# Norm columns as 64 equal ones, the gates in one product, and a new order around both norms of a transformer block

## The edit

`ada_columns` multiplies with 64 equal columns (`silu_same`, written by one more DVE copy) and loses its interleaved `keep_warm`; the counts of `keep_warm` become 16, 1 and 5. ACT splits the weights of units 4 to 6 after it has taken unit 0. Both gates come from one product 512 wide at step 3. Scores use 64 rows in place of 48 (the other 16 are ones in K and zeros in Q, or zeros). Four score banks from step 10 on (before: 12). The second norm's factors are computed after `NRM`, not before. At step 3, two maxima follow the scores at once.

```diff
@@ -81,7 +81,7 @@
     for s in range(STEPS):
         g, kt = divmod(s, TT)
         order.append(("scores", s))
-        maxima(min(issued[0] + 1, MAXIMA_BY[min(s, len(MAXIMA_BY) - 1)]))
+        maxima(min(issued[0] + (2 if s == 3 else 1), MAXIMA_BY[min(s, len(MAXIMA_BY) - 1)]))
         if s >= 2 and s % 2 == 0:
             order += [("values", s - 2), ("values", s - 1)]
         if kt == 2 and g < G - 1:
@@ -109,14 +109,16 @@
 PRELUDE = (*project(0), ("rows", 0), *project(1), ("rows", 1), *project(2), *project(3), 1, ("rows", 2), 1,
            ("rows", 3), *project(K_MID), *project(Q_MID), ("v", 0), ("v", 1), 2, *project(KQ_LAST), ("place",),
            ("place_rows",), ("max_turn", 0), 1)
-BESIDE = {0: (("take", KQ_LAST), ("v", 2)), 1: (("v", 3),), 3: (("gate", 0),), 7: (("gate", 1),)}
+BESIDE = {0: (("take", KQ_LAST), ("v", 2)), 1: (("v", 3),), 3: (("gates",),)}
 MAXIMA_BY = (7, 8, 8, 10, 11, 12, 12, 14, 15, 16)
 ORDER = attention_order()
 
 
-LATE_STEP = G * QT * PAIRS - TT
-
-WARM_INPUTS, WARM_NORM1, WARM_NORM2 = 15, 5, 3
+LATE_STEP = 10
+
+WARM_INPUTS, WARM_NORM1, WARM_NORM2 = 16, 1, 5
+
+SAME = 64
 
 
 def head_of(g, e, pair):
@@ -156,7 +158,7 @@
         w1, w2, wada = sb("w1", [P, KT, MLP]), sb("w2", [P, FT, C]), sb("wada", [P, KT, 6 * C])
         ident = sb("ident", [P, P])
         tnh, silu = sb("tnh", [P, KT]), sb("silu", [P, KT])
-        silu_wide = sb("silu_wide", [P, KT, P])
+        silu_wide, silu_same = sb("silu_wide", [P, KT, P]), sb("silu_same", [P, KT, SAME])
 
         g_whole, b_whole = sb("g_whole", [P, UNITS]), sb("b_whole", [P, UNITS])
         g_high, b_high = sb("g_high", [P, UNITS]), sb("b_high", [P, UNITS])
@@ -188,7 +190,8 @@
         OS = sb("OS", [P, 2, NQ])
         rden = sb("rden", [P, QT, GH])
         AQ, AT = sb("AQ", [P, QT, C]), sb("AT", [P, KT, NQ])
-        gate1, gate2 = sb("gate1", [P, C]), sb("gate2", [P, C])
+        gates = sb("gates", [P, 2, C])
+        gate1, gate2 = gates[:, 0, :], gates[:, 1, :]
         gbias1, gbias2 = sb("gbias1", [P, C]), sb("gbias2", [P, C])
         wpg = sb("wpg", [P, KT, C])
 
@@ -350,14 +353,13 @@
 
         @block.tensor
         def _(pe):
-            def ada_columns(bank, first, part, warm_bank=None):
+            def ada_columns(bank, first, part):
 
                 for c in range(part * KT, (part + 1) * KT):
                     for k in range(KT):
-                        if warm_bank is not None:
-                            keep_warm(1, warm_bank)
-                        mm = pe.matmul(bank[:, c:c + 1], wada[:, k, first * C + c * P:first * C + (c + 1) * P],
-                                       silu[:, k:k + 1], start=(k == 0), stop=(k == KT - 1))
+                        mm = pe.matmul(bank[:, c * SAME:(c + 1) * SAME],
+                                       wada[:, k, first * C + c * P:first * C + (c + 1) * P],
+                                       silu_same[:, k, :], start=(k == 0), stop=(k == KT - 1))
                 return mm
 
             def projection(k, t):
@@ -488,19 +490,18 @@
                         pe.wait_ge(full_ready[KQ_LAST], 1)
                         pe.wait_ge(high_ready[KQ_LAST], 1)
                     values_of(t)
-                if stage == "gate":
-
-                    m = a[0]
+                if stage == "gates":
+
                     pe.wait_ge(silu_ready, 2)
                     pe.wait_ge(ada_rest_in, 16)
-                    pe.wait_ge(max_copied, m + 2)
-                    c0 = (G_MLP if m else G_MSA) * C
-                    products(W[:, 0:C], lambda k: silu_wide[:, k, :],
-                             lambda k: wada[:, k, c0:c0 + C]).then_inc(gate_done, 1)
+                    pe.wait_ge(max_copied, 2)
+                    of_both = wada[:, :, :].rearrange("p k (s c) -> p k s c", c=C)[:, :, G_MSA:G_MLP + 1:G_MLP - G_MSA, :]
+                    products(W[:, :].rearrange("p (s c) -> p s c", s=2), lambda k: silu_wide[:, k, :],
+                             lambda k: of_both[:, k, :, :]).then_inc(gate_done, 1)
                 if stage == "ada":
 
                     for part in range(2):
-                        mm = ada_columns(ADA2_BANK, SH_MLP, part, MX[3])
+                        mm = ada_columns(ADA2_BANK, SH_MLP, part)
                     mm.then_inc(ada_done, 1)
                 if stage == "max_turn":
                     g = a[0]
@@ -532,8 +533,8 @@
                         for pair in range(PAIRS):
                             bank = score_bank(u)[:, pair * NQ:(pair + 1) * NQ]
                             half = slice(P // 2 * e, P // 2 * (e + 1))
-                            pe.matmul(bank, k_rows(g, e, pair, SPLIT_ROWS)[:, kt * P:(kt + 1) * P],
-                                      q_rows(g, e, pair, SPLIT_ROWS), start=True, stop=False)
+                            pe.matmul(bank, k_rows(g, e, pair, HALF_ROWS)[:, kt * P:(kt + 1) * P],
+                                      q_rows(g, e, pair, HALF_ROWS), start=True, stop=False)
                             mm = pe.matmul(bank, select[half, pair, :], MR[half, g % 2, :], start=False, stop=True)
                         mm.then_inc(scored, 1)
                 if stage == "values":
@@ -561,7 +562,7 @@
                     if g == 0:
                         pe.wait_ge(gate_raw, 1)
                     elif g == 1:
-                        pe.wait_ge(gate_raw, 2)
+                        pe.wait_ge(max_copied, 3)
                     elif g == 2:
                         pe.wait_ge(max_copied, G)
                     else:
@@ -680,7 +681,6 @@
                                scale=LA[:, 0, 0:1]).then_inc(ht0_ready, 1)
             act.wait_ge(ht0_ready, 2)
             act.activation(HTH[:, 0, 0, :], HT[:, 0, :], ACT.Copy).then_inc(tokens_high, 1)
-            weights(wqk_in, wqk[:, :, HALVED * P:UNITS * P], 0)
             act.wait_ge(cols_ready, 2)
 
             def scaled(dst, u, scale, bias, done):
@@ -700,6 +700,8 @@
                     act.wait_ge(qk_done, UNIT_ORDER.index(u) + 1)
                     scaled(HIGH, u, g_high, b_high, high_ready)
                     scaled(FULL, u, g_whole, b_whole, full_ready)
+                    if u == 0:
+                        weights(wqk_in, wqk[:, :, HALVED * P:UNITS * P], 0)
                 if stage == "place":
                     act.wait_ge(spare_ready, 1)
                     act.wait_ge(placed, 1)
@@ -710,10 +712,9 @@
                                    ACT.Copy).then_inc(act_placed, 1)
                 if stage == "v":
                     copy_values(a[0])
-                if stage == "gate":
-                    m = a[0]
-                    act.wait_ge(gate_done, m + 1)
-                    act.activation((gate1, gate2)[m][:, :], W[:, 0:C], ACT.Copy).then_inc(gate_raw, 1)
+                if stage == "gates":
+                    act.wait_ge(gate_done, 1)
+                    act.activation(gates[:, :, :].rearrange("p s c -> p (s c)"), W[:, :], ACT.Copy).then_inc(gate_raw, 1)
                 if stage == "max_turn":
                     g = a[0]
                     act.wait_ge(max_turned, g + 1)
@@ -780,12 +781,11 @@
                                        ALU.mult))
                 dve.tensor_tensor(LAB[:, m], scaled_wb[:, :, :], rest[:, m], ALU.add).then_inc(affine, 1)
 
-            def scales(n, done, meanwhile=lambda: None):
+            def scales(n, done):
 
                 dve.wait_ge(stats_ready, done)
                 ve_, rs_, sq_, err_ = (v[:, 0:n] for v in (ve, rs, sq, err))
                 dve.tensor_scalar(ve_, mv[:, 0:n, 1], EPS, None, ALU.add)
-                meanwhile()
                 dve.wait_ge(dev_ready, done)
                 link(dve.reciprocal(rs_, dev[:, 0:n]))
                 link(dve.tensor_tensor(sq_, rs_, rs_, ALU.mult))
@@ -802,7 +802,9 @@
                     dve.wait_ge(tanh_ready, 1)
                     link(dve.scalar_tensor_tensor(out=silu[:, :], in0=tnh[:, :], scalar=1.0, in1=col("cond", 0, KT),
                                                   op0=ALU.add, op1=ALU.mult))
-                    dve.tensor_scalar(silu[:, :], silu[:, :], 0.5, None, ALU.mult).then_inc(silu_ready, 1)
+                    link(dve.tensor_scalar(silu[:, :], silu[:, :], 0.5, None, ALU.mult))
+                    dve.tensor_copy(silu_same[:, :, :],
+                                    silu[:, :].unsqueeze(2).broadcast_to([P, KT, SAME])).then_inc(silu_ready, 1)
             ins.then_inc(stats_ready, 1)
             scales(TT, 1)
             dve.scalar_tensor_tensor(out=off[:, TT - 1:TT], in0=mv[:, TT - 1, 0:1], scalar=-1.0, in1=rs[:, TT - 1:TT],
@@ -812,9 +814,9 @@
                                   ALU.subtract, ALU.mult).then_inc(dve_normed, 1)
             dve.wait_ge(ada_done, 1)
             dve.wait_ge(rest_ready, 1)
-            link(add_shift(0, ADA_BANKS[0][:, 0:KT]))
+            link(add_shift(0, ADA_BANKS[0][:, 0:KT * SAME:SAME]))
             dve.wait_ge(ada_done, 2)
-            add_scale(0, ADA_BANKS[1][:, KT:2 * KT])
```

(14 more changed lines are left out.)

## The program it belongs to

```python
ada = silu(c) @ w_ada + b_ada
sh_msa, sc_msa, g_msa, sh_mlp, sc_mlp, g_mlp = [a[:, None, :] for a in split(ada, 6, axis=-1)]
h = _ln(x, ln1_w, ln1_b) * (1 + sc_msa) + sh_msa
x = x + gamma1 * g_msa * _attention(h, gamma_qkv, gamma_attn_out, w_qkv, b_qkv, w_proj, b_proj)
h = _ln(x, ln2_w, ln2_b) * (1 + sc_mlp) + sh_mlp
mlp = gelu(h @ w_fc1 + b_fc1, approximate=True) @ w_fc2 + b_fc2
x = x + gamma2 * g_mlp * mlp
```

## Baseline

| | us |
|---|---|
| median of 3 runs | 94.58 (91.78 to 95.08) |
| the profiled execution | 90.98 |
| its span, slowest core | 89.2 |
| PE busy | 79.5 |
| DVE busy | 46.1 |
| ACT busy | 51.7 |
| POOL busy | 51.2 |

### One profiled run, no edit

The page is one execution under the profiler, slowest core; times in us unless marked ns, Lnnn a source line. Parts: engine busy times, 40 slices in busy tenths (PEclk is TensorE's granted clock), DMA queues, the critical chain, the costliest instruction groups (busy, mean ns, idle before and its releaser), DMA issues.

```text
span 89.2 us, 1721 instructions; the slowest of 8 cores (87.7 to 89.2 us)
## 1 busy us (share of the span) xinstructions
PE 79.5 (89%) x596; PEld 61.9 (69%) x596; DVE 46.1 (52%) x102; ACT 51.7 (58%) x101; POOL 51.2 (57%) x100
## 2 busy tenths in 40 slices
PE   2996999999999889998999876999989749999980
PEld 2995999554977667665566634654669629999970
DVE  0548466136959597288848880020243497155230
ACT  5073764488663698667566646697637051598300
POOL 6989965574090019999999999999993000000000
PEclk9999655899999999999999999999999996599999
DMA  1679999999993222220000000000000000000003
GB/s 28 161 155 259 297 333 325 285 285 283 292 299 105 62 59 93 76 83 27 4 0 0 0 7 0 0 0 0 7 0 0 0 0 0 0 0 0 7 0 117
DMA packets 5544, 8.14 MB, mean 91 GB/s; under 512 B 800, under 2 KB 4256, under 8 KB 5536
## 3 DMA queue, kind: packets, MB, share of 16 engines
q1 hardware_dynamic: 5536, 8.03, 30.7%
HBM read 6.59 MB, written 0.26 MB: 77 GB/s over the span
## 4 chain that ended last, share of the span: by engine, by line
PE 73%; DVE 10%; DMA 5%; ACT 4%; SPq 2%; issue 2%
PE O L554 7%; PE MX L619 6%; PE ST L535 6%; DMA wada<-in_w_ada 5%; PE MX L461 5%; PE W L443 4%; PE ST L537 3%; PE ST L433 3%; PE ST L608 3%; PE MX L375 3%; DVE nm L857 3%; PE MX L608 3%; PE W L375 2%; PE W L369 2%; PE MX L364 2%
## 5 line engine op out<-in xcount | busy, mean ns | idle before, releaser
L857 DVE TENSOR_REDUCE nm<-MX 128x2 f32<-128x1024 f32 x16 | 19.0, 1221 | 7.8 <-PE MX L461 7.8
L535 PE MATMUL ST<-QP,KP 48*128 48x256 f32 x56 | 10.2, 324 | 1.3 <-ACT FULL L732 0.8
L535 PEld LDWEIGHTS ST<-QP,KP 48*128 48x128 f32 x56 | 7.4, 185 | 3.7 <-issue 3.5
L375 PE MATMUL W<-ident 128*128 128x128 f32 x40 | 8.1, 390 | 1.6 <-POOL ident L943 1.6
L732 ACT ACTIVATE PB<-ST 128x512 f32<-128x512 f32 x14 | 7.6, 600 | 3.2 <-PE ST L537 3.2
L1001 POOL TENSOR_TENSOR w_low<-FULL,UH 128x256 fp32r<-128x256 f32 x5 | 3.6, 734 | 9.8 <-ACT FULL L688 9.8
L537 PE MATMUL ST<-MR,select 64*128 64x256 f32 x56 | 9.2, 279 | 0.0
L375 PEld LDWEIGHTS W<-ident 128*128 128x128 f32 x40 | 7.8, 302 | 1.6 <-POOL ident L943 1.6
L732 ACT ACTIVATE FULL<-ST 128x512 f32<-128x512 f32 x14 | 7.6, 594 | 2.3 <-PE ST L537 2.3
L537 PEld LDWEIGHTS ST<-MR,select 64*128 64x128 f32 x56 | 7.3, 187 | 0.1
L461 PE MATMUL MX<-KP,QP 64*128 64x512 f32 x32 | 7.0, 432 | 0.3 <-ACT QP L709 0.3
(11 more groups left out here) (209 smaller groups left out, 197.2 us busy)
## 6 DMA issues: line engine op xcount, KB each, us to landing
wada<-in_w_ada SPq DMA_DIRECT2D x1, 1024.0 KB, 11.1
w<-in_w_fc SPq DMA_DIRECT2D x2, 512.0 KB, 15.1
w<-in_w_fc SPq DMA_DIRECT2D x1, 1024.0 KB, 18.9
RW<-in_rows SPq DMA_DIRECT2D x1, 896.0 KB, 13.5
X<-in_x SPq DMA_DIRECT2D x4, 128.0 KB, 2.9
wada<-in_w_ada SPq DMA_DIRECT2D x2, 256.0 KB, 5.2
wqk<-in_w_qk SPq DMA_DIRECT2D x1, 512.0 KB, 7.2
KP<-UH SPq DMA_DIRECT2D x8, 64.0 KB, 2.7
```

The costliest lines, as they stand in the source:

```text
L375: pe.matmul(bank[:, 0:P], ident[:, :], ident[:, :], start=True, stop=True)
L535: pe.matmul(bank, k_rows(g, e, pair, SPLIT_ROWS)[:, kt * P:(kt + 1) * P], q_rows(g, e, pair, SPLIT_ROWS), start=True, stop=False)
L857: dve.tensor_reduce(nm[:, g % 2, t, pair:GH:PAIRS], both, AX.X, ALU.max, negate=True).then_inc(maxed, 1)
```

## Timing with the edit

The edit saved 8.4% of the run time.

| | before | after |
|---|---|---|
| median, us | 93.25 (four runs, 91.78 to 95.08) | 84.27 (84.08 to 84.36) |
| the profiled execution | 90.98 | 84.25 |
| its span, slowest core | 89.2 | 82.4 |
| PE busy | 79.5 | 74.2 |
| DVE, ACT, POOL busy | 46.1, 51.7, 51.2 | 45.5, 50.9, 50.7 |

The ratio is 0.9163, 95% interval 0.9115 to 0.9212: faster by 7.7 us of 92. (Ratios leave disturbed executions out, so they are not the ratios of these medians.)

The account below looks back on a forecast made before the run. PE was taken to bound the kernel, busy 79.5 of 89.2 us. Terms 1.7 + 1.0 + 2.0 + 0.4 + 0.7 = 5.8 us gave 85.2 from the profiled 90.98, 88.8 from the median 94.58; likeliest 87.5, range 84.5 to 91.0.

Parts of the forecast that it names:

- First norm, 1.7 us for four warming products less and 1.0 for the clock: Before unit 0: four unneeded PE products go, 1.7 us on the path; 64 columns keep the clock up, 1.0 us more.
- Second norm, 2.0 us: Around the second norm: factors behind NRM and eight warming products fewer let PE transpose sooner, net 2.0 us.
- 0.4 us for the clock in the hidden layer: Hidden layer, behind the second norm: a gain of 0.4 us from the clock.
- Attention, 0.7 us: Attention: one product for both gates, extra banks and 64 rows together gain 0.7 us, mostly one wait for an exponential.
- The rival, that fewer warmers would pull the clock down: Gaps around both norms lower the clock: some 3 and 4 us lost against 5 saved, about 96.6 us; chance slower 0.04.

## Review

### Why the prediction came out low on the gain

**The main cause.** The kernel went from 93.25 to 84.27 us (ratio 0.9163). About 2.9 us of the 7.7 is a shorter path: cores whose TensorE clock never fell took 84.2 us before and take 81.35 now. The larger part, the 4.8 us that are left, is the clock. Before, nearly every core dropped from its upper level (2.4 GHz) to its lower (1.2 GHz) at one or more of three places, a different set on each core, at about 1.6 us for each 0.02 of mean clock; the slowest of eight, at 0.925 to 0.94, set the time. In the profiled execution after the change none of the three falls is left on any core, and in the timed ones no core of die 1 (cores 4 to 7) is below 0.99; die 0 runs at 0.96 to 0.97, by the milder clock told of at the end. In the first norm the cause is shown both ways: with the shift and scale products put back to one column and all else changed, 20 of 32 cores lost clock; with only their 64 columns put into the old kernel, none of the eight profiled cores lost it there.

The prediction said 87.5 us, with 84.5 to 91.0 as its range; the measured 84.27 lies 0.2 below the range. The direction was right, and so were the two norms as the main places; the sum of 5.8 us was short of 7.7. Term by term:

- *First norm, 1.7 us for four warming products less and 1.0 for the clock.* The total of 2.7 us is near what one core shows (2.9 between the slowest cores), but that is luck: its division is wrong, and this is the step that failed in kind. On the three cores of the kernel before whose clock had not fallen, all five warmers in place, the first maximum started at 17.19 to 17.24 us, no later than on any core after the change (17.32 to 17.77). So four warmers less were worth nothing to such a core, and some 0.2 us by another comparison (with the 64 columns alone the mean start is 17.70, with everything changed 17.54). All the rest is the clock: the five cores that had fallen started at 19.86 to 20.76, and with everything changed but one column in place of 64 the five that fell started at 18.73 to 20.13. I had priced the warmers at their duration in a stretch at half clock (2.34 us for five); at the full clock five take 1.28 us, and most of that passes while the tokens are still being written.
- *Second norm, 2.0 us.* Right in mechanism and size: between the standard deviation and the first hidden product it is 6.01 us before and 4.0 after on the cores at full clock (3.74 on the slowest core). Putting the factors back ahead of NRM costs 0.25 of it. The 64 columns with the eight interleaved warmers left in keep 6.06 us, so the remaining 1.8 us is the warmers. The new order gives little because a short DVE step takes 0.64 us instead of 0.16 while POOL still works; no run took POOL's product away to test that.
- *0.4 us for the clock in the hidden layer.* Mis-sized. The fall was on six of eight cores before and cost the slowest about 1.4 us. It takes both parts to be rid of it: 64 columns with the warmers and the long wait left in still show it on four of eight cores in the profiled run; one column with the wait shortened shows it on two of eight, and 8 of 32 cores over all runs are below full clock. With 64 columns and the stretch down from 6.01 to 4.27 us (all as changed but the factors ahead of NRM), on the same chip, none of 32 is.
- *Attention, 0.7 us.* The path is right: with the attention of before and the norms as changed, cores whose clock never fell take 0.7 us more, and 0.64 of it comes with the two extra banks, which remove a wait of 0.8 us for an exponential. What the prediction missed is the fall of the clock near 54 us. Four cores of the kernel before had it in the very execution that was read, but the prediction read only the slowest core, which had the other two. With the old attention put back, 12 of 32 cores lose clock and the kernel takes 86.83 us; with only the banks put back, 7 of 40 do. These two ran on another chip than the changed kernel's other variants, without the changed kernel beside them, so the count of zero that they stand against is from elsewhere.
- *The rival, that fewer warmers would pull the clock down.* The reverse happened. In the first norm four of five warmers went and the clock stayed at 1.00 through units 0 to 3 on all eight cores of the profiled execution.

The Trainium skill, "TensorE: Matmul & The Clock Gate", Part 1, says that the gate has two settings, chosen by how busy TensorE has recently been, and that the moment of a change differs from run to run of the same kernel. The traces agree on the two settings and on the chance: rows of 0.50 and 1.00, and the same program with different falls on different cores of one execution. By that rule the expected time of this kernel is a matter of chances per core, and the time of eight is their worst.

What stays open: which cores fall in a given run, and what exactly lets the clock go in attention. PE's record ahead of the attention fall is the same on cores that fell and on one that didn't (with only the 64 columns changed, PE was busy for 1.10 and 1.48 us of the windows 50 to 52 and 52 to 54 us on core 4, which fell, and for 1.13 and 1.49 on core 2, which did not).

### What to carry to other kernels

Read the granted clock of every core, not only of the slowest: here that one showed two falls of three, and a table of span against mean clock gave both the price of a fall and the time of a core without one. Compare a stretch on cores that fell with the same stretch on cores that did not: three of the eight cores of the kernel before would have shown, ahead of any run, that its first norm could gain nothing but clock. Before pricing a warming product, price it at the full clock, and ask first what let the clock fall; here it was products of a single column before the first norm's transposes, such products together with a long wait in the second norm, and something in the old attention, perhaps its longer waits of PE. When a time is the worst of eight cores, a fall that hits one core in four is paid in nearly every run.

### What the runs showed of the hardware

- Products with one moving column kept PE's row full and still lost the clock: 16 such passes filled 62.08 to 63.9 us and the next 2 us ran at 0.55. This was so on two of eight cores (0.55 and 0.50); on the six others the same passes were followed by 1.00. The same passes with 64 columns took as long (1.89 us against 1.84), so the padding was free.
- In the profiled execution of the kernel after, all four cores of die 0 ran part of attention at 0.81 of the clock, a level between the two. Windows of core 0 of the kernel after:

```profile
24.00:30.00 6.00, 5.65 (x39) 4.46 (x40) 4.51 (x7) 3.62 (x7) 0.00 (x0) 0.81 0.78 227
30.00:40.00 10.00, 10.00 (x89) 5.77 (x89) 6.11 (x7) 6.63 (x14) 9.39 (x19) 0.86 0.18 64
```

  The mean clock of die 0 was 0.96 to 0.97 in all five of that kernel's executions; it cost 0.7 us in the profiled one (die medians 82.3 and 81.6 us) and 0.9 on average. The same page of the Trainium skill, Part 1, tells of a peak-current limit that takes a whole die to 13/16 of the clock, 0.8125, once three of its cores run dense products; the level and its reach over one die agree. Three busy cores were not enough for it here, though: die 1 of the same executions, the profile of the kernel before and the profiles of the six experiments, all with eight cores at work, do not show it.
- Two DVE instructions stretched until one of POOL's ended. Besides the step of 0.64 us above, one core with the factors ahead of NRM (core 5) started its tokens late. Its inputs came late, and DVE began the last of three equal steps at 9.60 us. The first two took 0.41 us, this one 2.96, ending at 12.56, and POOL wrote zeros from 9.72 to 12.41. PE waited 1.29 us for it, and the core took 83.4 us at full clock, where the other seven took 81.4 to 81.8. On core 4 of the same execution the three steps ended at 9.17, ahead of such a clash. The two ends agree to 0.15 us in the one case and 0.01 in the other; no run separates the two engines to prove the cause.
